# Second attention: raw keys and queries, 32x32 block solver, four corner tiles for the head products

### Which function is being tuned?

```
k, q = short_conv(x @ Wk.T), short_conv(x @ Wq.T)      # 4 taps
v = silu(short_conv(x @ Wv.T));  beta = sigmoid(x @ Wbeta.T)   # one per token and head
k = k / (norm(k) + 1e-6);  q = q / (norm(q) + 1e-6)
b = beta * k;  v = beta * v
# per chunk and head, carry W_t and W_avg (64x64)
T = tril(b_i @ k_i.T, -1)
U = inv(eye + T) @ (v_i - b_i @ W_t)
O = q_i @ W_avg * a + q_i @ W_t * (1 - a) + (T_mat * (q_i @ k_i.T)) @ U
W_t, W_avg = W_t + k_i.T @ U, coef1 * W_avg + coef2 * W_t + k_i.T @ (U * w_i)
# after all chunks
y = (O * rsqrt(mean(O * O) + 1e-6) * rms_w) @ Wout.T + bout
```

### Which lines change?

Keys and queries are kept raw after the convolution. Their norms come from the diagonal of K K^T (keys, a strip at a time) and from a sum of squares of transposed queries, and enter as one scalar per token and head; the queries' norm is folded into the last RMS step. The 64x64 triangular system is cut in 32x32 blocks: the two diagonal blocks of all heads and the chunks of a strip (128 systems) are put one on each partition through DRAM, solved in 31 steps on VectorE, and put back through DRAM; the off-diagonal block comes from two 32-wide products (`yy`, `zz`). The repeated squaring is gone. A head's product may now stand on any of the four 64x64 corners of TensorE, and the order of heads goes round the four. The weights are loaded per projection in a ring of four instead of three projections at a time in a ring of two. The order list is new.

```diff
+def head_parts(g, p):
+    return g >> 2, (g >> 1) & 1, g & 1
+
+
+def at_alpha(g, p):
+
+    y, a, b = head_parts(g, p)
+    return p ^ a, 4 * p + 2 * y + b
+
+
+def at_beta(g, p):
+
+    y, a, b = head_parts(g, p)
+    return p ^ b, 4 * p + 2 * a + y
+
+
...
+def quads(to, row):
+
+    heads = [(g, p) for g in range(8) for p in range(2)]
+    return sorted(heads, key=lambda h: (to(*h)[1] % 4, row(*h), to(*h)[0]))
+
+
+def row_channel(g, p):
+    return p
+
+
+def row_first(g, p):
+    return at_alpha(g, p)[0]
+
+
+def row_second(g, p):
+    return at_beta(g, p)[0]
...
+def b_unit(u):
+
+    ev = [("px", u), ("pm", u), ("pr", u), ("pc", u), ("sv", u)]
+    if unit_of(u)[1] == 2:
+        ev.append(("sl", u))
+    if u + RU < SU * BS:
+        ev.append(("wl", u + RU))
+    return ev
+
...
+def b_norms(s):
+
+    steps = [[("g", s, 0), ("gc", s, 0), ("dg", s, 0)], [("g", s, 1), ("gc", s, 1), ("dg", s, 1)],
+             [("g", s, 2), ("gc", s, 2), ("dg", s, 2)], [("g", s, 3), ("gc", s, 3), ("dg", s, 3)],
+             [("nk", s), ("nn", s), ("ts", s, 0), ("ts", s, 1)], [("ts", s, 2), ("ts", s, 3), ("ei", s)],
+             [("dt", s), ("dl", s)], []]
+    return steps
+
+
+def b_solver(s, per):
+
+    steps = [[("so", s, k) for k in range(k0, min(31, k0 + per))] for k0 in range(0, 31, per)]
+    steps[-1] = steps[-1] + [("ft", s), ("fs", s)]
+    return steps
+
+
+def b_corner(s):
+    return [[("fl", s)], [], [("yy", s), ("ye", s)], [("zz", s), ("ze", s), ("ds", s, 0)]]
+
+
+def b_chunk(i):
+
+    lv = [[("tv", i), ("vs", i), ("tk", i), ("kt", i)], [("kw", i), ("x", i), ("sk", i), ("sm", i)],
+          [("tq", i), ("qq", i)], [("ax", i), ("u", i)], [("qw", i), ("qd", i)],
+          [("ku", i), ("w", i), ("s0", i)], [("s1", i), ("o", i), ("oq", i)], [("rd", i)]]
+    if i + 2 < NDC:
+        lv[2].append(("tl", i + 2))
+    if i % 4:
+        lv[1].append(("ds", i // 4, i % 4))
+    return lv
...
+    def lay(*columns):
+        for m in range(max(len(c) for c in columns)):
+            for c in columns:
+                if m < len(c):
+                    plan.extend(c[m])
+
...
+    for s in range(BS):
+        units = [[b_unit(SU * (s + 1) + 8 * i + n) for n in range(8)] for i in range(3)] if s + 1 < BS else [[], [], []]
+        outs = [b_out(o) for o in range(8 * (s - 1), 8 * s)] if s > 0 else []
+        for j in range(4):
+            i = 4 * s + j
+            more, extra = [[] for _ in range(8)], [[] for _ in range(8)]
+            dense = units[j] if j < 3 else outs
+            if s == BS - 1:
+                dense = {0: [[]] * 6 + outs[:2], 1: [[]] * 2 + outs[2:5], 2: [[]] * 2 + outs[5:8], 3: []}[j]
+            if j == 0 and s > 0:
+                more = b_turn(s - 1)
+            if j == 0 and s == 0:
+                more = [[], b_corner(0)[2], b_corner(0)[3]] + b_beta(1)
+            if s + 1 < BS:
+                if j == 1:
+                    more = b_norms(s + 1)
+                if j == 2:
+                    more = b_solver(s + 1, 3)[:8]
+                if j == 3:
+                    more = b_solver(s + 1, 3)[8:] + b_corner(s + 1)
+                    if s + 2 < BS:
+                        extra = b_prep(2 * s + 4) + b_prep(2 * s + 5) + b_beta(s + 2)
+            if s == 5 and j == 0:
+                plan.extend(rows_group(0))
+            lay(dense, more, b_chunk(i), extra)
+    lay(b_turn(BS - 1))
+    plan.extend(rows_group(1))
...
+        elif kind == "dt":
+            sp.wait_ge(C["b_dn"].sem, B_AT["ts", n, 3])
+            if n > 0:
+                sp.wait_ge(C["b_dl"].sem, 16 * n)
+            for tau in range(2):
+                for blk in range(2):
+                    a = 64 * tau + 32 * blk
+                    sp.dma_start(sT[:, 64 * blk + 32 * tau:64 * blk + 32 * tau + 32, :],
+                                 flat(K.bT, 0, 1)[a:a + 32, :, 32 * blk:32 * blk + 32]
+                                 ).then_inc(C["b_dt"].sem, 16)
+        elif kind == "dl":
+            sp.wait_ge(C["b_dt"].sem, 64 * (n + 1))
+            if n > 0:
+                sp.wait_ge(C["b_dn"].sem, B_AT["so", n - 1, 30])
+            sp.dma_start(K.bSI.ap()[:, :], K.sol[0][:, :]).then_inc(C["b_dl"].sem, 16)
+        elif kind == "fs":
+            sp.wait_ge(C["b_dn"].sem, B_AT["so", n, 30])
+            if n > 0:
+                sp.wait_ge(C["b_fl"].sem, 128 * n)
+            sp.dma_start(K.sol[2][:, :], K.bE.ap()[:, :]).then_inc(C["b_fs"].sem, 16)
+            sp.wait_ge(C["b_an"].sem, B_AT["ft", n])
+            sp.dma_start(K.sol[1][:, :], K.bF.ap()[:, :]).then_inc(C["b_fs"].sem, 16)
+        elif kind == "fl":
+            sp.wait_ge(C["b_fs"].sem, 32 * (n + 1))
+            if n == 0:
+                sp.wait_ge(C["b_az"].sem, 1)
+            if n >= 2:
+                sp.wait_ge(C["b_hp"].sem, B_AT["ax", 4 * (n - 2) + 3])
+            for blk in range(2):
+                for tau in range(2):
+                    a = 64 * tau + 32 * blk
+                    sp.dma_start(flat(K.bAt, n, 2)[a:a + 32, :, 32 * blk:32 * blk + 32],
+                                 sF[:, 64 * blk + 32 * tau:64 * blk + 32 * tau + 32, :]).then_inc(C["b_fl"].sem, 16)
+            if n >= 1:
+                sp.wait_ge(C["b_hp"].sem, B_AT["zz", n - 1])
+            for p in range(2):
+                for tau in range(2):
+                    e1 = K.bE1.ap()[64 * p:64 * p + 32, 512 * tau:512 * tau + 512].rearrange("a (q k) -> a q k", k=32)
+                    sp.dma_start(e1, sE[:, 32 * tau + 16 * p:32 * tau + 16 * p + 16, :]
+                                 ).then_inc(C["b_fl"].sem, 16)
...
-def by_head(t, out, lhs, rhs, start=True):
-
-    for g in range(8):
-        for p in range(2):
-            h = slice(64 * p, 64 * p + 64)
-            mm = t.matmul(out(g)[h], lhs(g)[h], rhs(g)[h], start=start, stop=True, tile_position=(64 * p, 64 * p),
-                          skip_group_check=True)
-    return mm
...
+    def product(dst, to, row, lhs, rhs, start=True, only=None):
+
+        for g, p in quads(to, row):
+            c, P = to(g, p)
+            r = row(g, p)
+            if only is not None and (g & 1) != only:
+                continue
+            if start == "bank":
+                first = P % 4 == 0
+            else:
+                first = start
+            mm = t.matmul(dst[64 * c:64 * c + 64, P // 4, P % 4, :], lhs(g, p, slice(64 * r, 64 * r + 64)),
+                          rhs(g, p, slice(64 * r, 64 * r + 64)), start=first, stop=(start != "bank"),
+                          tile_position=(64 * r, 64 * c), skip_group_check=True)
+        return mm
 
...
-        elif kind == "nm":
-            t.wait_ge(C["b_sq"].sem, n + 1)
-            b = strip_bank(ev, "b_ns", n + 1)
-            t.matmul(b[:, 0:512], K.cHALF.ap()[:, :], K.bsqr.ap()[:, :], start=True, stop=True
-                     ).then_inc(C["b_hm"].sem, 1)
-        elif kind == "bb":
-            c = n % 8
-            t.wait_ge(C["b_sg"].sem, n // 8 + 1)
-            b = strip_bank(ev, "b_bv", n + 1)
-            t.matmul(b[:, 0:WB], K.cS16Tb.ap()[:16, c * 128:(c + 1) * 128], K.beta.ap()[:16, :], start=True, stop=True
-                     ).then_inc(C["b_bb"].sem, 1)
         elif kind == "om":
...
+        elif kind == "g":
+            t.wait_ge(C["b_pc"].sem, 3 * (SU * n + 8))
+            b = product_pair(ev)
+            product(b, at_alpha, row_channel, kf, kf).then_inc(C["b_hp"].sem, 1)
+        elif kind == "yy":
+            T4, A4 = b_blocks(K.bT, 0, 1), b_blocks(K.bAt, n, 2)
+            t.wait_ge(C["b_dn"].sem, B_AT["ts", n, 3])
+            t.wait_ge(C["b_fl"].sem, 128 * (n + 1))
+            b = product_pair(ev, 128)
+            for m in range(4):
+                for g, p in quads(at_eps, row_first):
+                    c, P = at_alpha(g, p)
+                    r = slice(64 * c + 32, 64 * c + 64)
+                    mm = t.matmul(b[64 * p:64 * p + 32, c, m, 32 * (P % 4):32 * (P % 4) + 32], T4[r, p, m, P % 4, 0:32],
+                                  A4[r, p, m, P % 4, 32:64], start=True, stop=True, tile_position=(64 * c + 32, 64 * p),
+                                  skip_group_check=True)
+            mm.then_inc(C["b_hp"].sem, 1)
...
-        elif kind == "n2":
-            t.wait_ge(C["b_iv"].sem, B_AT["R1", n])
-            b = chunk_bank(ev, "b_ia", B_AT["N2", n])
-            by_head(t, lambda g: b[:, g, :], R(1), N(0)).then_inc(C["b_im"].sem, 1)
...
-        elif kind == "j16":
-            t.wait_ge(C["b_ia"].sem, B_AT["N8", n])
-            t.wait_ge(C["b_iv"].sem, B_AT["P3", n])
-            by_head(t, lambda g: J1[:, g, :], N(1), RP(0)).then_inc(C["b_im"].sem, 1)
...
+            at, x = b_blocks(K.bAt, n // 4, 2), spots(K.bX.ap()[:, :])
+            t.wait_ge(C["b_dn"].sem, B_AT["ds", n // 4, n % 4])
+            t.wait_ge(C["b_dc"].sem, B_AT["x", n])
+            b = product_pair(ev)
+            product(b, at_gamma, row_first, lambda g, p, r: at[r, p, n % 4, at_alpha(g, p)[1] % 4, :],
```

(151 more changed lines are left out.)

631 lines of the change are left out of this document (323 added, 308 removed), and 8 rows, old and new, of the table B_CHANNEL.

### What did one profiled run look like?

One profiled execution on the slowest core, in us unless ns is written; L12 is line 12 of the kernel. 1 busy time (PEld: TensorE's weight loads), 2 busy tenths in 40 slices (PEclk: granted clock), 3 DMA queues, 4 the chain that ended last, 5 costly groups with the idle time before them and its releaser, 6 DMA issues.

```text
span 4584.0 us, 92762 instructions; the slowest of 8 cores (4513.0 to 4584.0 us)
## 1 busy us (share of the span) xinstructions
PE 4019.9 (88%) x34986; PEld 2960.0 (65%) x35036; DVE 2471.9 (54%) x4191; ACT 1882.8 (41%) x2942; POOL 370.5 (8%) x804
## 2 busy tenths in 40 slices
PE   5999999998589895788999899899989999478989
PEld 4777776675344453577788787777878788444444
DVE  1335533354588782545544554545455554279876
ACT  2323333232577661334343334334343432077655
POOL 0011111010011110000000000000000000001111
PEclk7899999898799997899999999999999999679999
DMA  6223332234111113212122132222222211411111
GB/s 216 72 95 119 109 101 75 74 102 149 40 33 56 37 42 119 88 50 69 53 72 83 67 94 71 80 73 71 92 66 81 71 60 41 148 32 39 47 37 56
DMA packets 117712, 352.88 MB, mean 77 GB/s; under 512 B 26616, under 2 KB 51832, under 8 KB 104344
## 3 DMA queue, kind: packets, MB, share of 16 engines
q1 hardware_dynamic: 117272, 346.94, 23.8%
HBM read 304.88 MB, written 42.01 MB: 76 GB/s over the span
## 4 chain that ended last, share of the span: by engine, by line
PE 69%; DVE 13%; issue 6%; ACT 5%; DMA 4%; DVEq 2%; SPq 1%; ACTq 0%; POOL 0%; POOLq 0%
PE pair L442 15%; PE pair L980 14%; PE pair L1044 13%; PE pair L1842 7%; PE pair L1831 5%; PE pair L473 5%; PE pair L1066 4%; DVE bnrm L1328 3%; DMA fsc<-s_r 2%; PE pair L1145 1%; DVE bytes L1940 1%; DMA tin<-fw 1%; PE pair L458 1%; DVE bcnv L1318 1%; DVE hbuf L1886 1%
## 5 line engine op out<-in xcount | busy, mean ns | idle before, releaser
L442 PE MATMUL pair<-alnT,aw 128*128 128x256 f32 x3072 | 744.0, 404 | 35.0 <-ACT arel L533 34.1
L1044 PE MATMUL pair<-blnT,bwk 128*128 128x256 f32 x3072 | 723.5, 391 | 50.8 <-DVE kqbv L1339 39.8
L442 PEld LDWEIGHTS pair<-alnT,aw 128*128 128x128 f32 x3072 | 616.0, 203 | 158.8 <-issue 68.8
L1044 PEld LDWEIGHTS pair<-blnT,bwk 128*128 128x128 f32 x3072 | 581.6, 194 | 149.7 <-issue 66.8
L1318 DVE SCALAR_TENSOR_TENSOR bcnv<-braw,bconv,bcnv 128x256 f32<-128x256 f32 x576 | 283.0, 491 | 623.2 <-ACT bcnv L1203 581.0
L1831 PE MATMUL pair<-xq,w1q 128*128 128x512 bf16 (+2 forms) x2510 | 484.5, 351 | 14.5 <-DVE gbuf L1878 11.1
L1842 PE MATMUL pair<-w2q,qbuf 128*128 128x512 fp8e4 x2048 | 467.1, 384 | 9.0 <-ACT qbuf L2008 9.0
L1831 PEld LDWEIGHTS pair<-xq,w1q 128*128 128x128 fp8e4 x2560 | 261.5, 102 | 236.1 <-issue 52.3
L1842 PEld LDWEIGHTS pair<-w2q,qbuf 128*128 128x128 bf16 x2048 | 202.5, 99 | 249.2 <-issue 20.3
L980 PE MATMUL pair<-bRP,bN 64*64 64x64 f32 (+1 forms) x6144 | 308.0, 253 | 7.2 <-ACT bN L1232 7.2
L1202 ACT ACTIVATE braw<-pair,bbias 128x256 f32<-128x256 f32 x192 | 90.4, 471 | 504.1 <-PE pair L1044 499.3
(11 more groups left out here) (206 smaller groups left out, 5191.0 us busy)
## 6 DMA issues: line engine op xcount, KB each, us to landing
bwk<-bWkqv SPq DMA_DIRECT2D x64, 1536.0 KB, 7.9
tin<-fw SPq DMA_DIRECT2D x128, 512.0 KB, 4.7
bwo<-bWout SPq DMA_DIRECT2D x32, 1024.0 KB, 6.3
rbuf<-s_x SPq DMA_DIRECT2D x64, 256.0 KB, 2.7
xt<-s_x SPq DMA_DIRECT2D x30, 512.0 KB
aw<-aWqkv SPq DMA_DIRECT2D x24, 512.0 KB, 14.9
axt<-x_in SPq DMA_DIRECT2D x16, 512.0 KB, 4.4
ares<-x_in SPq DMA_DIRECT2D x32, 256.0 KB, 2.8
```

The costliest lines, as they stand in the source:

```text
L442: mm = t.matmul(bank(K, b)[:, 0:AW], w[:, m, k, :], a_lnT(K, s)[:, k, :], start=(k == 0), stop=(k == 7))
L1044: mm = t.matmul(b[:, 0:WB], w[:, k, :], lnT[:, k, :], start=(k == 0), stop=(k == 7))
```

### What were the times without the change?

| what | value |
|---|---|
| three timed runs | 4565.92, 4727.91 (median), 4951.62 us |
| profiled execution | 4585.59 us, span 4584.0 us |
| share of the span, whole kernel | PE 88%, PEld 65%, DVE 54%, ACT 41%, POOL 8% |
| attention B, first to last | about 1765 to 3967 us of the span |
| stretch 2300 to 3400 us | PE 92%, DVE 52%, ACT 37% busy, granted clock 0.97 to 0.98 |

### What happened to the run time?

Run time went down by 14.6%.

The kernel with the change takes 0.854 of the time of the kernel before (95% interval 0.839 to 0.869). Its lowest run is 3912.92 us, which is also its profiled execution; the lowest of before is 4565.92 us. Executions on eight cores differ by several per cent when one die runs at a lower granted clock, so the medians (4211.86 and 4665.96 us, 4 runs each) lie above these, and the ratio leaves such runs out.

The account below looks back on a forecast made before the run. TensorE was taken to bound attention B: its work falls from about 2050 to 1480 us, plus 150 us stalls and 100 us gaps, so about 1750 instead of 2200 us; profiled 4585 becomes 4135, raised to 4170 us, range 4000 to 4400.

Parts of the forecast that it names:

- the products of the heads: TensorE in attention B: head products fall from 965 us to 480 us over 32 chunks, taking 480 us off.
- norm and beta: TensorE in attention B: their matmuls go, about 100 us, of which 65 us of busy time is the norm's.
- The old head products: TensorE before: 15 narrow and 6 wide products a chunk, 30 us, or 965 us for 32 chunks.
- the price of a head product on four corners: TensorE after: 9 narrow products at 1.25 us and 2 wide at 1.89 us a chunk, 480 us in all.
- 50 us off for four corners: TensorE in attention B: four corners instead of two may shorten each product further, counted as 50 us.
- the 32-wide ones: TensorE in attention B: the 32-wide corner products bring back some 60 us.
- the timed median of before: Whole kernel: it lay above the profiled execution, so the forecast went from near 4135 us to 4170 us.
- its relief from 215 us of reciprocals: VectorE: loses 215 us of reciprocals and most of its inverse, gains the solver, ends near 60% busy.
- The solver's 248 steps: VectorE in attention B: two operations on 176 elements on average and a drain, 0.8 us a step, 200 us.
- the trips: DRAM trips in attention B: 10,000 pieces of 128 bytes a strip, 45 us a strip, half hidden; 150 us of stalls.
- the first strip: Attention B: has nothing beside it; 100 us counted for it together with other gaps.
- half of 149: DMA queue: small packets should cost half the mean packet's 149 ns on one of 16 engines, 45 us a strip.

### Why the prediction had the direction and missed the size

**The cause.** The change made the kernel faster because it took 658 us of matmul work off TensorE in attention B, a stage in which TensorE was busy for 1960 of 2210 us before and for 1302 of 1582 us after; the time in which it was not busy hardly moved (250 and 280 us). By groups of instructions, which overlap a little and add up to 716 us, 495 are the eleven products of the repeated squaring, 108 the matmuls that spread the norms and beta, and 162 the other head products, which run on four corners of TensorE instead of two and went from 446 to 284 us; 29 us of new small products and some 20 us in the other groups come back. That the work sets the time was tested by putting eleven unread products per chunk back. In the old manner (two corners, both neighbours in one PSUM bank) they added 334 us of TensorE work and 279 us to the stage, 0.84 us for each; on four corners 184 us of work and 202 us to the stage, 1.1 us for each. At these rates the squaring's 495 us are worth some 410 to 540 us and the largest part of the 628 us by which the stage shortened (an estimate from those runs).

**The direction and the cause were forecast.** The prediction named TensorE as the bound and took off 480 us for the products of the heads and 100 us for norm and beta. The old head products it put at 965 us; the rows have 940. Norm and beta were 108.

**The step that failed: the price of a head product on four corners.** The prediction priced the nine narrow and two wide products that remain at the old 1.25 and 1.89 us, took 50 us off for four corners and added 60 us for the 32-wide ones, 490 us together. They measured 209 + 74 + 23 = 307 us. At the prices measured before, the nine and two would have taken 465 us, so four corners took 181 us off where 50 were counted, and the 32-wide products cost 23 us where 60 were. The prediction therefore let TensorE's work in the stage fall by 570 us (2050 to 1480), where its busy time fell by 658 us. The miss of the whole time, 257 us (4170 forecast, range 4000 to 4400, 3913 measured), has four parts: 88 us of TensorE work, 90 us of idle time that did not come (below), 45 us in stages that the change leaves alone, and 35 us that were added because the timed median of before lay above its profiled run.

**What four corners do.** The 50 us had no row behind them. The trace has the rate: on each corner a record of 64 columns starts every 58 ns, so that two corners side by side take 29 ns a record and four take 15. A product of 32 records alone, with its filling and its end, took 1.15 us before and 0.69 us after. Extra products kept to two corners in the new kernel cost 29.7 ns a record, the same number on four corners 16.3 ns. When only the order of the heads was changed, one diagonal of corners first and then the other, TensorE's work rose by 77 us and the time by about 50 us; that looks like the 50 us of the prediction, but the second diagonal starts after 0.29 us beside the first, so that run takes only part of the four corners away. No run keeps all the kernel's own products to two corners, and what the four are worth in time is an estimate: 181 us of work at 0.84 to 1.1 us for each, 150 to 200 us.

**The bank of PSUM is not the reason.** In the kernel before both heads of a pair wrote one bank on different partitions, in the new one each half of TensorE's rows writes a bank of its own, so the bank was an obvious rival. But as long as only two corners run, pairs that write one bank and pairs with a bank each both step by 58 ns. In the Trainium skill the page "TensorEngine Tiling (Array Packing)" says under "Gotcha 1: PSUM Pressure" that different row tiles write to different PSUM banks and cannot access the same one at once. This case shows no time lost when two row tiles write one bank on different partitions, and the measurement decides here. Four corners with both row halves in one bank were not run.

**A reading error beside it.** The prediction took a piece of the chain, 96 records in 3.76 us, for three narrow products. The timeline shows one wide between two narrow ones. It did little harm to the sum of before, since a narrow product's busy time was 36.8 x 32 = 1.18 us a set when its filling is counted, near the 1.25 used.

**VectorE's part.** The prediction gave its relief from 215 us of reciprocals no share. Taking just these out of the old kernel gave 123 us in the stage and 143 us between the lowest runs, so they had some share, but by far not the 628 us. In the new kernel the same 215 us put back cost 144 to 176 us: with less work on TensorE and the solver in its queue VectorE now ends many of TensorE's waits, though it is busy for only 55% of the stage. The solver's 248 steps took 171 us of busy time, where 200 were forecast.

**The trips through DRAM.** The prediction let the time in which TensorE is not busy grow from 150 us (2200 less 2050) to 270 us, for the trips, the first strip and other gaps. It was 250 us before and 280 us after, so it grew by 31 us and not by 120. That the level came out near 270 is luck: the old kernel's own waits (69 us for VectorE's X, 40 us for its scaled keys and queries) were counted too low and went away, and other waits took their place. The added packets, most of them pieces of 128 bytes, cost some 21 ns on one of 16 engines, not half of 149, and TensorE waited for their landing for 17.5 us in all. The larger wait, 142 us for the normalised x against 47 before, lies behind the solver's last steps and the store that the same queue has to issue first. The granted clock is lower in such gaps: in 2380 to 2420 us TensorE was busy for 27 of 40 us and granted 0.74, and over the stage 0.90 instead of 0.96. The page "DMA: Bandwidth & Descriptors" of the Trainium skill has, under "Specifications", 512 bytes as the least piece for full rate; 128 KB in pieces of 128 bytes took 5.3 us here where 512 KB in whole rows took 4.1, which agrees. That the load of x would come earlier in another order was not tried, and what those gaps cost in all stays open.

### What carries over to other kernels?

Where TensorE is bound by many small products, count its busy time by groups and shapes, and price what remains with the new placement, not the old: here the same 1024 records fell from 36.6 to 23.5 us. Let neighbouring 64x64 products go round all four corners: that halves the step from record to record. Before an edit to the order is taken to switch something off, look in the timeline whether it does: the order by diagonal left four corners running beside each other for much of the time. And price what is left on an engine off the bound both ways: the same 215 us of VectorE work was worth 123 us of stage in the old kernel and 160 us in the new one.

### What was unexpected of the hardware?

A corner of 64x64 takes a record of an fp32 product of 64 columns every 58 ns, and with four corners running as with two: two take 29 ns a record, four 15 ns. Whether two neighbours on different row halves write one PSUM bank on different partitions or a bank each makes no difference to that. Products on one diagonal of corners do not hold back those on the other that stand behind them in the order; these started 0.29 us later, with 10 of the first 16 records under way. And 104,880 more packets through the DMA queue, most of them pieces of 128 bytes on the way through DRAM and back, made TensorE wait for only 17.5 us, because work is laid between their issue and their use.
